# Adding each looked-up field's picked rows on TensorE in the steps of the next field, instead of summing them on VectorE first

**Profile.** The page is one execution under the profiler, slowest core; times in us unless marked ns, Lnnn a source line. Parts: engine busy times, 40 slices in busy tenths (PEclk is TensorE's granted clock), DMA queues, the critical chain, the costliest instruction groups (busy, mean ns, idle before and its releaser), DMA issues.

```text
span 376.3 us, 6788 instructions
## 1 busy us (share of the span) xinstructions
PE 341.4 (91%) x1970; PEld 295.7 (79%) x1970; DVE 225.1 (60%) x583; ACT 237.5 (63%) x212; POOL 279.7 (74%) x296
## 2 busy tenths in 40 slices
PE   0559999999999999999999999999999999995675
PEld 0547887888798988888789878887888879885664
DVE  8245566566657657775776666666675676524232
ACT  1078587788676777778767666787777766740000
POOL 7777777777777777777777777777777777777770
PEclk9999999999999999999999999999999999998555
DMA  9899995884588359844955588459732323233331
GB/s 175 183 333 133 338 151 80 185 223 68 141 198 225 67 126 220 201 82 110 252 149 79 140 221 209 63 123 249 191 39 27 27 28 28 30 26 24 28 26 8
DMA packets 53630, 48.97 MB, mean 130 GB/s; under 512 B 18786, under 2 KB 48010, under 8 KB 52570
## 3 DMA queue, kind: packets, MB, share of 16 engines
q1 hardware_dynamic: 40208, 39.00, 35.2%
q0 software_dynamic: 9120, 9.36, 25.2%
q10 hardware_dynamic: 4266, 0.19, 1.1%
HBM read 48.38 MB, written 0.14 MB: 129 GB/s over the span
## 4 chain that ended last, share of the span: by engine, by line
PE 69%; POOL 13%; DVE 6%; issue 5%; DMA 4%; ACT 1%; POOLq 0%; DVEq 0%; ACTq 0%; SPq 0%
PE looked_ps L653 45%; PE projected_ps L641 19%; POOL emb L348 13%; PE hidden_ps L665 5%; DMA row_bc<-digits_dram 2%; DVE tableT L487 2%; DMA digits_dram<-digitsT 1%; DMA last_emb<-in_L_rec_tables,row_index 1%; DVE key L473 1%; DMA sparse_sb<-in_r_sparse_x 1%; DVE picked L520 1%; ACT onehot L380 1%; PE last_ps L665 1%; DVE own L496 0%; DVE embT L550 0%
## 5 line engine op out<-in xcount | busy, mean ns | idle before, releaser
L348 POOL DMA_INDIRECT emb<-in_L_rec_tables,row_index x284 | 275.9, 971 | 87.1 <-issue 86.0
L380 ACT ACTIVATE onehot<-key,bias 128x2048 fp32r<-128x2048 f16 x104 | 208.4, 2006 | 51.0 <-PE looked_ps L653 44.5
L653 PE MATMUL looked_ps<-onehot,parts 128*128 128x512 f32 x832 | 222.3, 408 | 12.0 <-ACT onehot L380 8.7
L653 PEld LDWEIGHTS looked_ps<-onehot,parts 128*128 128x128 f32 x832 | 148.2, 190 | 45.2 <-ACT onehot L380 8.9
L641 PEld LDWEIGHTS projected_ps<-w_bd,tableT 128*128 128x128 f32 x800 | 105.3, 196 | 16.4 <-DMA w_bd<-in_L_rec_tw 9.2
L641 PE MATMUL projected_ps<-w_bd,tableT 128*128 128x64 f32 x800 | 104.7, 275 | 9.3 <-DMA w_bd<-in_L_rec_tw 9.3
L496 DVE COPY own<-projected_ps 128x128 f32<-128x128 f32 (+1 forms) x104 | 29.6, 285 | 83.9 <-PE projected_ps L641 83.3
L487 DVE STREAM_TRANSPOSE tableT<-table 128x512 f32<-128x512 f32 (+1 forms) x104 | 70.7, 680 | 0.0
L388 ACT ACTIVATE parts<-diff 128x128 fp32r<-128x128 f32 (+1 forms) x104 | 31.6, 303 | 46.7 <-DVE diff L502 35.6
L509 DVE TENSOR_TENSOR parts<-diff,parts 128x128 fp32r<-128x128 f32 (+1 forms) x104 | 28.7, 276 | 26.6 <-ACT parts L388 26.6
L550 DVE STREAM_TRANSPOSE embT<-emb 128x512 f32<-128x512 f32 x35 | 24.6, 703 | 19.3 <-DMA emb<-in_L_rec_tables,row_index 19.3
(11 more groups left out here) (68 smaller groups left out, 32.4 us busy)
## 6 DMA issues: line engine op xcount, KB each, us to landing
table<-in_L_rec_tables SPq DMA_DIRECT2D x7, 3072.0 KB
row_bc<-digits_dram SPq DMA_DIRECT2D x8, 1024.0 KB
last_emb<-in_L_rec_tables SPq DMA_DIRECT2D x384, 0.2 KB
emb<-in_L_rec_tables,row_index POOLq DMA_INDIRECT x284, 3.5
h_bc<-digits_dram SPq DMA_DIRECT2D x8, 512.0 KB, 5.0
table<-in_L_rec_tables SPq DMA_DIRECT2D x1, 2048.0 KB
table<-in_L_rec_tables SPq DMA_DIRECT2D x1, 1024.0 KB, 6.1
table<-in_L_rec_tables SPq DMA_DIRECT2D x8, 53.0 KB
```

The lines of the kernel that those rows point to most:

```text
L348: pool.indirect_dma_start(out=to, out_offset=None, in_=rows_v, in_offset=bass.IndirectOffsetOnAxis(ap=row_index[:, at:at + 1].bitcast(u32) ...
L380: act.activation(onehot[:, j % SLOTS, :], key[:, s % 2, :], ACT.Sigmoid, bias=bias[:, g:g + 1], scale=STEEP).then_inc(onehot_ready, 1)
L653: last = pe.matmul(looked_ps[q][:, :], parts[:, j % SLOTS, part, :], onehot[:, j % SLOTS, q * BANK:(q + 1) * BANK], start=g == 0 and part ...
```

**Timings so far.**

| what | before |
|---|---|
| median of three runs | 377.85 us |
| the profiled execution: time, span | 378.06 us, 376.3 us |
| TensorE matmul, weight load | 341.4 us (91%), 295.7 us (79%) |
| GpSimd | 279.7 us (74%) |
| ScalarE | 237.5 us (63%) |
| VectorE | 225.1 us (60%) |
| VectorE's sums of picked rows | 28 in 18.8 us |
| granted TensorE clock, 300 to 340 us; 352 to 377 us | 1.00; 0.50 |

**Task.**

```python
B, F, D, DENSE, CARD = (2048, 26, 64, 13, 12500)
H_BOT, H_TOP = (8, 16)
dense_out = jnp.maximum(dense_x @ w1 + b1, 0.0) @ w2 + b2
emb = jax.vmap(lambda t, idx: t[idx], in_axes=(0, 1), out_axes=1)(tables, sparse_x)
interaction = jnp.concatenate([emb.reshape(emb.shape[0], -1), dense_out], axis=1)
logits = jnp.maximum(interaction @ tw1 + tb1, 0.0) @ tw2 + tb2
return jax.nn.sigmoid(logits)
```

**Patch.** VectorE no longer sums the picked rows, and the buffer of the sum is gone. The picked rows alternate between two buffers by field. TensorE adds each bank of them to the hidden layer on its own: banks 0 to 3 of a field in steps 1 to 4 of the next one, those of the last field after the last step. That is 16 products for each of 8 fields in place of 16 in all. The constants behind the schedule of the chunks change too; worked out with the new ones, the first chunk of the last row group is taken in step 103, and 8 chunks instead of 9 are left for after the steps.

```diff
@@ -68,7 +68,7 @@
 
 
 
-    FIRST_STEP, STEP, ADD, ISSUED, GATHER, LANDS = 20.0, 2.8, 0.9, 4.3, 1.26, 8.0
+    FIRST_STEP, STEP, ADD, ISSUED, GATHER, LANDS = 22.0, 2.98, 0.95, 4.3, 1.26, 5.0
     chunk_of_step, taken = [], 0
     for j in range(STEPS):
         tg, pair = CHUNKS[min(taken, len(CHUNKS) - 1)]
@@ -155,8 +155,7 @@
         diff = sb("diff", [P, 2, P])
         parts = sb("parts", [P, SLOTS, 2, P], f32r)
         onehot = sb("onehot", [P, SLOTS, B], f32r)
-        picked = sb("picked", [P, B])
-        picked_sum = sb("picked_sum", [P, B])
+        picked = sb("picked", [P, 2, B])
 
         weighted = sb("weighted", [P, TGS * QS, H_TOP])
         logits = sb("logits", [P, QS, TGS])
@@ -205,22 +204,21 @@
         onehot_ready = sem("onehot_ready")
         bank_done = sem("bank_done")
         picked_ready = sem("picked_ready")
-        picked_summed = sem("picked_summed")
+        picked_added = sem("picked_added")
         dense_turned = sem("dense_turned")
         dense_w_in_psum = sem("dense_w_in_psum")
         dense_w_ready = sem("dense_w_ready")
         bottom_in_psum = sem("bottom_in_psum")
         bottom_ready = sem("bottom_ready")
         add_h_ready = sem("add_h_ready")
-        others_ready = sem("others_ready")
         logits_ready = sem("logits_ready")
         result_ready = sem("result_ready")
         stored = sem("stored")
 
         EARLY = 4
         DENSE_STEP = 1
-        SUM_STEP = 1
-        KEY_STEP = SUM_STEP + BANKS
+        PICKED_STEP = 1
+        KEY_STEP = 5
         DENSE_WEIGHTS = 4 + 4 + 4
 
         def fill(n):
@@ -511,20 +509,13 @@
 
             def pick(s):
                 dve.wait_ge(h_loaded[s % 2], fill(s // 2 + 1))
-                to = picked if s else picked_sum
                 if s >= 2:
-                    dve.wait_ge(picked_summed, (s - 1) * BANKS)
+                    dve.wait_ge(picked_added, (s - 1) * BANKS)
                 for q in range(BANKS):
                     cols = slice(q * BANK, (q + 1) * BANK)
                     dve.wait_ge(bank_done, ((s + 1) * GROUPS - 1) * BANKS + q + 1)
-                    dve.scalar_tensor_tensor(to[:, cols], h_bc[:, s % 2, q, :], part_f[:, 1:2], looked_ps[q][:, :],
+                    dve.scalar_tensor_tensor(picked[:, s % 2, cols], h_bc[:, s % 2, q, :], part_f[:, 1:2], looked_ps[q][:, :],
                                              ALU.is_equal, ALU.mult).then_inc(picked_ready, 1)
-
-            def sum_picked(s, q):
-                cols = slice(q * BANK, (q + 1) * BANK)
-                dve.wait_ge(picked_ready, s * BANKS + q + 1)
-                dve.tensor_tensor(picked_sum[:, cols], picked_sum[:, cols], picked[:, cols], ALU.add)\
-                   .then_inc(picked_summed, 1)
 
             def turn_last_chunk(n):
                 tg, pair = CHUNKS[n]
@@ -592,8 +583,6 @@
                                   dense_sb[:, :, :].rearrange("p (t g) k -> p g t k", t=T4)).then_inc(dense_turned, 1)
                 if j == DENSE_STEP + 1:
                     dense_part_w()
-                if s >= 2 and 0 <= g - SUM_STEP < BANKS:
-                    sum_picked(s - 1, g - SUM_STEP)
                 if s + 1 < LOOKED_UP and 0 <= g - KEY_STEP < BANKS:
                     make_key(s + 1, g - KEY_STEP)
                 if chunk_of_step[j] is not None:
@@ -601,8 +590,6 @@
                 if j + LEAD < STEPS:
                     low(j + LEAD)
             pick(LOOKED_UP - 1)
-            for q in range(BANKS):
-                sum_picked(LOOKED_UP - 1, q)
             for n in late_chunks:
                 turn_chunk(n)
 
@@ -617,7 +604,7 @@
                    .then_inc(logits_ready, 1)
 
             dve.wait_ge(head_weights, fill(2))
-            dve.wait_ge(others_ready, 1)
+            dve.wait_ge(picked_added, LOOKED_UP * BANKS)
             head(slice(0, LAST_TG), hidden_ps[:, 0:LAST_TG * UNITS])
             dve.wait_ge(chunk_added, len(CHUNKS))
             head(slice(LAST_TG, TGS), last_ps[:, 0:UNITS])
@@ -691,14 +678,16 @@
                     pe.matmul(hidden(tg), bottomT[:, tg * P:(tg + 1) * P], dense_w[:, :, :].rearrange("p q h -> p (q h)"),
                               start=False, stop=False)
 
-            def add_picked():
-                pe.wait_ge(add_h_ready, 1)
-                pe.wait_ge(picked_summed, (LOOKED_UP - 1) * BANKS)
+            def add_picked(s, q):
+
+                if s == 0 and q == 0:
+                    pe.wait_ge(add_h_ready, 1)
+                pe.wait_ge(picked_ready, s * BANKS + q + 1)
                 for tg in range(TGS):
-                    for q in range(QS):
-                        last = pe.matmul(hidden(tg)[:, q * H_TOP:(q + 1) * H_TOP], picked_sum[:, q * BANK + tg * P:q * BANK + (tg + 1) * P],
-                                         add_h[:, :], start=False, stop=tg == LAST_TG - 1 and q == QS - 1)
-                last.then_inc(others_ready, 1)
+                    first = q * BANK + tg * P
+                    last = pe.matmul(hidden(tg)[:, q * H_TOP:(q + 1) * H_TOP], picked[:, s % 2, first:first + P], add_h[:, :],
+                                     start=False, stop=s == LOOKED_UP - 1 and q == QS - 1 and tg == LAST_TG - 1)
+                last.then_inc(picked_added, 1)
 
             for j in range(LEAD):
                 project(j)
@@ -713,12 +702,15 @@
                     dense_bottom()
                 if j == DENSE_STEP + 4:
                     dense_top()
+                if j >= GROUPS and 0 <= j % GROUPS - PICKED_STEP < BANKS:
+                    add_picked(j // GROUPS - 1, j % GROUPS - PICKED_STEP)
                 if waiting is not None:
                     add_chunk(waiting)
                 waiting = chunk_of_step[j]
             if waiting is not None:
                 add_chunk(waiting)
-            add_picked()
+            for q in range(BANKS):
+                add_picked(LOOKED_UP - 1, q)
             for n in late_chunks:
                 add_chunk(n)
```

**Estimate beforehand.** TensorE was to set the end: steps to 362.3 us, then 0.9 (chunk) + 3.3 (four banks) + 7.2 (eight late chunks) = 373.7 us, about 0.8 us after its old end at 372.9 us. Forecast 378.5 us, range 374.8 to 382.5.

**Outcome.** Run time went up by 2.5%.

| | before | after |
|---|---|---|
| median | 377.73 us | 388.11 us |
| all runs | 377.42 to 379.41 us | 384.45, 386.48, 389.74, 389.76 us |
| mean granted clock of these runs, in that order | | 0.982, 0.980, 0.974, 0.975 |
| ratio, 95% interval | | 1.0252 [1.0162, 1.0342] |
| the profiled execution: time, span | 378.06 us, 376.3 us | 384.45 us, 382.7 us |

A forecast was written before the change was run, and what follows sets the result against it.

The forecast's parts named there:

- TensorE's steps are bound, and a bank costs 0.82 us: In TensorE's steps: 28 banks at 0.82 us add 23 us, so the steps end near 362.3 us instead of 339.3 us.
- sixteen columns are hardly cheaper than 64: At half clock on TensorE: eight narrow matmuls with 16 columns took 1.87 us, against 1.98 us for eight with 64.
- The slack before: TensorE before the change: some 27 us from its last step to the last gather's landing, which the change spends.
- TensorE then sets the end: At the kernel's end: the gathers end ahead of TensorE, which sets the new end about where it was.
- The price of the chunk and the four banks behind the steps: On TensorE right after the steps: one chunk at 0.9 us and four banks at 3.3 us.
- Eight late chunks at 0.9 us each: At TensorE's end: eight late chunks, none able to start sooner, take 7.2 us, ending at 373.7 us.
- The sums were off the path, and without them the train of gathers ends one or two microseconds earlier: VectorE's 18.8 us of sums weren't on the path; without them GpSimd's gathers end one or two microseconds earlier.
- The other side: In TensorE's steps: banks at only 0.65 us end them at 357.5 us, giving 375.3 us; faster by over 0.5% had 0.27.
- the case called likeliest: For the whole kernel: a time within 0.5% of the kernel before, chance 0.40.

**Why the prediction missed: the work was sized right, the clock was not.**

The main cause of the slowdown: the products that the change puts on TensorE move its end behind the gathers', and the tail of narrow matmuls after the last lookup then falls to 1.2 GHz. In the profiled execution 10.4 us of that tail ran at half clock, which cost 5.2 us; its span grew by 6.4 us, from 376.3 to 382.7 us. With two dense matmuls set behind each chunk and bank of the tail the clock stayed at full, the late chunks took 0.84 us instead of 1.51 us each, and the kernel took 386.0 us, against 388.11 us, with 6.4 us more work on TensorE (one of its four executions, without a trace, took 396.74 us at a lower mean clock). With the products of seven fields left out the kernel took 375.58 us. The dense matmuls differ from the tail's in width, 512 columns against 64 and 16, and in type, float32r with one entry a product against fp32 with two; no run separates the two.

- **TensorE's steps are bound, and a bank costs 0.82 us.** Right. 28 banks moved the end of the last lookup from 339.3 to 362.77 us, 23.5 us or 0.84 us a bank; 362.3 us was forecast. That sixteen columns are hardly cheaper than 64 was right at full clock too: behind the steps a bank took 0.85 to 0.90 us and a chunk 0.84 us. The slack before was misread: some 27 us is the time from the last step to the issue of the last gather, and to its landing at 370.06 us it is 30.8 us. No term of the sum used it.
- **TensorE then sets the end.** Right: the chain of waits holds no gather after the change. The price of the chunk and the four banks behind the steps was right too: 4.4 us (362.77 to 367.14 us) for 4.2 us.
- **Eight late chunks at 0.9 us each, since "TensorE, kept busy, would do the last chunk at full clock".** This step failed. They took 12.11 us instead of 7.2 us, which is 4.9 of the 5.6 us by which TensorE ended later in the profiled execution than forecast (379.25 instead of 373.7 us). The half clock of the kernel before, where a chunk took 1.98 us, was tied to TensorE's not being kept busy; there the fall had come after a gap of 4.1 us. But the tail after the change has no idle time, and the clock fell all the same, at 368.8 us. What stopped at 362.77 us was the wide lookup matmul; moving six chunks into the last six steps, so that four of them run before the last lookup, took the same kernel to 381.67 us with not one matmul less.
- **The sums were off the path, and without them the train of gathers ends one or two microseconds earlier.** Right in kind and a little small: the last gather was issued at 363.71 us instead of 366.76 us, 3.1 us earlier, but that is of no use while TensorE ends later. With the products of seven fields left out as well it was 2.7 us, and 1.9 us in the kernel's time.
- **The other side, a bank at 0.65 us and a faster kernel.** It did not happen, as a bank took 0.84 us.

The forecast was 378.5 us, with a range up to 382.5 us. A full-clock tail alone would have left the profiled execution at 384.45 - 5.2 = 379.2 us, within 0.5% of the kernel before, which was the case called likeliest. The size of the miss varies from run to run: a mean clock of 0.982 over 382.7 us is 13.8 us at half clock ((1 - 0.982) x 382.7 / 0.5), of which 3.45 us lie after TensorE's end, and 0.974 over the 387.9 us span of the run of 389.74 us is 20.2 us. If TensorE was busy in the 6.4 us between them, half of that, 3.2 us, is clock. The remaining 2 us or so of the 5.3 us between these runs stay open, and so does where the clock was low, as only one of the four runs has a trace here.

The Trainium skill, "TensorE: Matmul & The Clock Gate", in its part on the clock gate, says that the throttled state is the default and that activity releases it. The traces show two levels, 1.00 and 0.50, and a clock that came back with work: with the products of seven fields left out it was at 0.50 when TensorE resumed at 265.54 us after a gap, and at 1.00 again from about 273.6 us. The row does not show the throttled state at the start of the changed kernel: it reads 1.00 over the first 10 us, in which TensorE was busy for 0.73 us. And TensorE's busy share by the profile was 1.00 on both sides of the fall in the changed kernel's tail, so the busy row does not tell which level the engine gets.

**What to carry to other kernels.**

Price matmuls behind the last dense stage at the clock which the trace shows for a tail of that kind, not at that of the steps: here 1.51 us on average, over a tail that began at full clock, against 0.84 us for the same eight entries in the steps. An engine off the end but without gaps has only the slack up to the wait that ends last, and work moved to it makes its own tail start later, so that the tail must be priced as well. If narrow work can be put between dense matmuls instead of behind them, the order alone is worth microseconds, here 6.4 us by the medians and 2.8 us by the profiled executions.

**What the runs showed of the hardware that was not expected.**

- The granted clock fell with TensorE fully busy. After the last lookup it stayed at full for 6.1 us in the changed kernel, 6.4 us with the chunks moved forward, and 2.8 us with the products of seven fields left out (fall at about 352.0 us, last lookup ended at 349.1 us); what came between were only matmuls of 64 and 16 columns. With two matmuls of 512 columns after every eight narrow entries it didn't fall in 17 us, from the last lookup to TensorE's end at 380.63 us, in the execution that has a trace. With four of them it stayed at full in the tail too, but had been at half from about 45.1 to 48.6 us, behind the small matmuls of the dense branch and again with TensorE fully busy.
- The granted-clock row itself can mislead at the start: it reads 1.00 there in all six traces, yet the first lookup of the changed kernel, at 23.59 us, took 3.78 us where later ones take 1.90 us. Why is open.
- Busy rows don't show the fall: in the changed kernel's tail matmuls and weight loads filled 1.00 of each microsecond before and after it. The Trainium skill, "Trainium Kernel Development and Optimization", under Performance Expectations, calls matmul busy time a bad metric for the distance to the roofline, as matmuls are pipelined; the trace agrees, with a busy share of 1.00 at 11 entries a microsecond and at 6.
- In the kernel before, a gather on GpSimd that started at 341.82 us took 2.17 us, where 0.94 us is the rule, while VectorE did its last four sums in a row:

```profile
340.68 2.49 DVE L526 TENSOR_TENSOR picked_sum<-picked_sum,picked 128x512 f32<-128x512 f32 x4
```

Without sums, in the changed kernel, the longest gather was 1.39 us, and the busy time of the 284 gathers went from 275.9 to 272.8 us; these 3.1 us are what the last gather's issue moved forward. Whether the sums cause this by sharing something with GpSimd was not tried.
